# Second graph stage between two sums: state and messages summed by TensorE in PSUM, output bias by a three-row product, maximum and difference read from PSUM

**Profile.** One profiled execution on the slowest core, in us unless ns is written; L12 is line 12 of the kernel. 1 busy time (PEld: TensorE's weight loads), 2 busy tenths in 40 slices (PEclk: granted clock), 3 DMA queues, 4 the chain that ended last, 5 costly groups with the idle time before them and its releaser, 6 DMA issues. The chain is left out here.

```text
span 4826.5 us, 55642 instructions
## 1 busy us (share of the span) xinstructions
PE 3200.2 (66%) x12357; PEld 2382.7 (49%) x12357; DVE 3455.9 (72%) x5645; ACT 1660.6 (34%) x4307; POOL 3254.5 (67%) x2803
## 2 busy tenths in 40 slices
PE   6999999999825444434999344463444537777786
PEld 3444454444424444433898234453344427777542
DVE  7999999999976555554888455663556865555588
ACT  4666666666622111111555211121111332222144
POOL 4777777777646888887999777717777247777100
PEclk9999999999986555556999556686656766655798
DMA  3111111111043334444232100031000330000022
GB/s 109 46 46 44 45 42 45 45 45 45 25 114 79 59 60 59 59 66 76 77 80 77 17 7 7 7 101 22 7 7 7 81 82 7 7 7 7 8 73 65
DMA packets 399121, 224.56 MB, mean 47 GB/s; under 512 B 106218, under 2 KB 369198, under 8 KB 398978
## 3 DMA queue, kind: packets, MB, share of 16 engines
q1 hardware_dynamic: 279698, 203.40, 14.8%
q0 software_dynamic: 119296, 19.68, 6.8%
HBM read 158.12 MB, written 64.76 MB: 46 GB/s over the span
## 5 line engine op out<-in xcount | busy, mean ns | idle before, releaser
L1291 PE MATMUL ps<-arena 128*128 128x128 f32 x2976 | 655.0, 408 | 627.3 <-DVE arena L1803 569.7
L755 POOL DMA_INDIRECT extra<-x_t,srci x784 | 764.3, 975 | 260.5 <-issue 245.1
L1291 PEld LDWEIGHTS ps<-arena 128*128 128x128 f32 x2976 | 608.3, 311 | 664.2 <-issue 652.1
L1195 PE MATMUL ps<-edge_in,wl 17*128 17x512 f32 x784 | 702.0, 1073 | 18.2 <-DVE arena L1572 13.0
L739 POOL DMA_INDIRECT sums<-cmb,sidx x392 | 613.4, 1565 | 138.4 <-issue 116.4
L701 POOL DMA_INDIRECT xg<-in_x,xidx x392 | 480.1, 1225 | 213.6 <-issue 116.0
L688 POOL DMA_INDIRECT ft_t<-fts,fidx x392 | 507.4, 1294 | 143.4 <-issue 120.0
L1803 DVE TENSOR_TENSOR arena<-jmask,ps 128x1024 f32<-128x1024 f32 (+1 forms) x174 | 212.4, 1221 | 492.0 <-ACT ps L1001 483.9
L1820 DVE TENSOR_TENSOR arena<-arena,ps 128x128 f32 x1488 | 425.8, 286 | 186.1 <-DVE arena L1820 31.7
L1234 PE MATMUL ps<-arena 128*128 128x128 f32 x992 | 224.0, 417 | 443.8 <-DVE arena L1653 347.1
L755 POOL DMA_INDIRECT extra<-h_t,srci x392 | 369.9, 944 | 215.6 <-issue 210.8
(11 more groups left out here) (230 smaller groups left out, 5955.7 us busy)
## 6 DMA issues: line engine op xcount, KB each, us to landing
edge_in<-far_row SPq DMA_DIRECT2D x98, 256.0 KB
ain<-in_src_row SPq DMA_DIRECT2D x56, 448.0 KB, 3.8
sums<-zero SPq DMA_DIRECT2D x132, 144.0 KB, 3.0
arena<-rel_t SPq DMA_DIRECT2D x63, 256.0 KB, 4.0
x_t<-yout SPq DMA_DIRECT2D x28, 448.0 KB, 3.4
xin<-x_t SPq DMA_DIRECT2D x28, 448.0 KB, 4.5
extra<-x_t,srci POOLq DMA_INDIRECT x784, 2.3
ain<-x_t SPq DMA_DIRECT2D x28, 448.0 KB, 5.6
```

What stands on the lines that cost most here:

```text
L755: pool.indirect_dma_start(dy[:, t, :], None, table, bass.IndirectOffsetOnAxis(ap=srci[:, t:t + 1], axis=0)).then_inc(d_gathered[n % QUEUE] ...
L1195: last = pe.matmul(ps[k][:, h * ET:(h + 1) * ET], wl[:, (k * CH + h) * P:(k * CH + h + 1) * P], eft[b][:, :], start=True, stop=True)
L1291: last = pe.matmul(slot_sums(k, n)[:, j * P:(j + 1) * P], oneh[b][:, j * P:(j + 1) * P], placed[b][:, j * P:(j + 1) * P], start=True, stop ...
```

**Starting point.**

| | us |
|---|---|
| time, median of 3 (lowest, highest) | 4827.21 (4826.66, 4828.86) |
| the profiled execution's own time | 4828.34 |
| its span | 4826.5 |
| VectorE busy in the span | 3455.9 |
| TensorE busy in the span | 3200.2 |
| second stage: first sum of a tile (L1902) starts | 3770.68 |
| second stage: VectorE scales the last tile (L1974) from | 3932.59 |
| of the 60 us from 3800 to 3860: VectorE busy | 59.32 |
| the same 60 us: TensorE, ScalarE, GpSimd busy | 35.01, 23.68, 18.99 |
| the same 60 us: granted TensorE clock, as a share of full speed | 0.73 |

**Task.**

```python
    def _L2_gnn_ref(x, edge_index, eps1, w1a, b1a, w1b, b1b, eps2, w2a, b2a, w2b, b2b):
        def _gin_conv(x, src, dst, eps, wa, ba, wb, bb, n_nodes):
            agg = jax.ops.segment_sum(x[src], dst, num_segments=n_nodes)
            h = (1.0 + eps) * x + agg
            h = jax.nn.relu(h @ wa + ba) @ wb + bb
            return h
        ...
        h = jax.nn.relu(_gin_conv(x, src, dst, eps1, w1a, b1a, w1b, b1b, n))
        h = _gin_conv(h, src, dst, eps2, w2a, b2a, w2b, b2b, n)
        return jax.nn.log_softmax(h, axis=1)
    ...
    x = _layernorm(x + _L2_gnn_ref(x, edge_index, ...), axis=-1)
```

**Modification.** TensorE forms the turned sum of a tile itself, with two products into the same place in PSUM: the state times a scaled identity and the messages times the identity. The output bias, split into three bf16 parts, is a product of three rows of ones with three rows of bias, into which the second product adds. VectorE reads maximum and difference from PSUM. The lists are offset anew: ScalarE turns tile t+5 at step t, and VectorE works at the softmax of tile t+2. SyncE waits for TensorE's turn of a tile (`g_tps`) where it waited for VectorE's sum (`g_y`), and the late load moves ahead of the store.

```diff
@@ -249,6 +249,9 @@
         zz, yy, yT = (tile_of(k) for k in range(3, 6))
         yTs, hTs, exs, zcs = ([tile_of(5 + k), tile_of(9 + k)] for k in range(4))
         vvs = [vv[:, :], tile_of(13)]
+        own_ident = sb("own_ident", [P, P])[:, :]
+        out_bias, out_ones = sb("out_bias", [PARTS, P], BF16), sb("out_ones", [PARTS, P], BF16)
+        bias_part, bias_rest = sb("bias_part", [PARTS, PARTS, F], BF16), sb("bias_rest", [PARTS, 4, F])
         gate_set = [extra[:, 0:4 * UNIT], arena[:, (N_ACC + 1) * UNIT:(N_ACC + 5) * UNIT]]
         gates = [[t[:, a * UNIT:a * UNIT + W] for a in range(4)] for t in gate_set]
         rh, nn, zx, mT = (tile_of(k) for k in (14, 11, 12, 13))
@@ -310,6 +313,7 @@
             return ps[0] if n > TYPES_DONE and n % 2 else ps[2]
 
         w_mean, x1_folded, x1b_out = sem("w_mean"), sem("x1_folded"), pair("x1b_out")
+        bias_split = sem("bias_split")
         node_in, late_in, stored = pair("node_in"), pair("late_in"), pair("stored")
         v_done, s_own, s_xm, s_sq, s_ln, s_sd, y_done = (
             sem(n) for n in ("v_done", "s_own", "s_xm", "s_sq", "s_ln", "s_sd", "y_done"))
@@ -431,6 +435,7 @@
                                      .broadcast_to((P, 2, F, F)), ALU.mult)
 
         NODE_PHASES = 5
+        BIAS_MADE = 11
 
 
         node_loads = [[(xin, x), (ain, ft_t)], [(xin, sums[0]), (ain, sums[1]), (rin, sums[2])], [(xin, x2_t)],
@@ -528,14 +533,14 @@
                 sum_by_destination(ph - 2)
                 for t in range(NODE_TILES + 2):
                     if t + 2 < NODE_TILES:
-                        wait(g_y, NODE_TILES * (ph - 2) + t + 1)
+                        wait(g_tps if ph == 3 else g_y, NODE_TILES * (ph - 2) + t + 1)
                         load(t + 2)
                     n = t - 2
+                    if ph in late_loads and n + 1 >= 0 and n + 3 < NODE_TILES:
+                        wait(l_t, n + 2)
+                        load_late(n + 3)
                     if n < 0:
                         continue
-                    if ph in late_loads and n + 2 < NODE_TILES:
-                        wait(l_t, n + 1)
-                        load_late(n + 2)
                     wait(y_done, node_count(ph, 0, n) + 1)
                     sp.dma_start(rows(node_store[ph], 0, n), tiled(yout[n % 2][:, :])).then_inc(stored[n % 2], 16)
                 for b in range(2):
@@ -1106,13 +1111,13 @@
                 act.wait_ge(s_ln, n + 1)
                 act.activation(st[:, 3, :], st[:, 2, :], ACT.Exp, scale=-0.5).then_inc(s_sd, 1)
 
-            for t in range(-3, NODE_TILES):
-                gin_hidden(1, t + 2)
-                gin_turned(1, t + 3)
-                gin_exp(t + 1)
+            for t in range(-5, NODE_TILES):
                 gin_square(t)
-                gin_ln(t + 1)
+                gin_exp(t + 2)
                 gin_factor(t)
+                gin_ln(t + 2)
+                gin_hidden(1, t + 4)
+                gin_turned(1, t + 5)
             sum_by_destination(2)
 
             def gru(i, c):
@@ -1342,11 +1347,19 @@
                 if not 0 <= t < NODE_TILES:
                     return
                 n = NODE_TILES * q + t
-                pe.wait_ge(g_y, n + 1)
                 if t:
                     pe.wait_ge(g_tsb, n)
+                if q:
+                    wait_loaded(pe, 3, 0, t)
+                else:
+                    pe.wait_ge(g_y, n + 1)
                 for g in range(PACKS):
-                    last = pe.transpose(ps[0][:, g * P:(g + 1) * P], yy[:, g * P:(g + 1) * P], ident)
+                    o, pack = ps[0][:, g * P:(g + 1) * P], slice(g * P, (g + 1) * P)
+                    if q:
+                        pe.matmul(o, xin[t % 2][:, pack], own_ident, start=True, stop=False)
+                        last = pe.matmul(o, acc[:, t * W + g * P:t * W + (g + 1) * P], ident, start=False, stop=True)
+                    else:
+                        last = pe.transpose(o, yy[:, pack], ident)
                 last.then_inc(g_tps, 1)
 
             def gin_hidden(q, t):
@@ -1367,10 +1380,12 @@
                 hidden = hTs[t % 2]
                 pe.wait_ge(g_hsb, n + 1)
                 if t:
-                    pe.wait_ge(g_o, n)
+                    pe.wait_ge(l_zc if q else g_o, t)
                 for g in range(PACKS):
-                    last = pe.matmul(ps[2][:, g * P:(g + 1) * P], hidden[:, g * P:(g + 1) * P], bd[2 * q + 1][:, :],
-                                     start=True, stop=True)
+                    o = ps[2][:, g * P:(g + 1) * P]
+                    if q:
+                        pe.matmul(o, out_ones[:, :], out_bias[:, :], start=True, stop=False)
+                    last = pe.matmul(o, hidden[:, g * P:(g + 1) * P], bd[2 * q + 1][:, :], start=not q, stop=True)
                 last.then_inc(g_ops, 1)
 
             def gin(q):
@@ -1381,6 +1396,8 @@
 
             gin(0)
             sum_by_destination(1)
+            pe.wait_ge(bias_split, BIAS_MADE)
+            wait_sums(pe, 1)
             gin(1)
             sum_by_destination(2)
 
@@ -1763,6 +1780,32 @@
                     expand(0, n)
                 expand_steps(dve, step)
 
+            def split_bias():
+
+                b = prm[0:PARTS, A_B2B:A_B2B + F]
+                part = lambda k: bias_part[:, k, :]
+                rest = lambda k: bias_rest[:, k, :]
+                at = lambda k: ident[0:PARTS, k:k + 1]
+                dve.memset(out_ones[:, :], 1.0).then_inc(bias_split, 1)
+                dve.tensor_scalar(own_ident, ident, prm[:, A_EPS2:A_EPS2 + 1], None, ALU.mult).then_inc(bias_split, 1)
+                dve.tensor_copy(part(0), b).then_inc(bias_split, 1)
+                dve.wait_ge(bias_split, 3)
+                dve.tensor_tensor(rest(0), b, part(0), ALU.subtract).then_inc(bias_split, 1)
+                dve.wait_ge(bias_split, 4)
+                dve.tensor_copy(part(1), rest(0)).then_inc(bias_split, 1)
+                dve.wait_ge(bias_split, 5)
+                dve.tensor_tensor(rest(1), rest(0), part(1), ALU.subtract).then_inc(bias_split, 1)
+                dve.wait_ge(bias_split, 6)
+                dve.tensor_copy(part(2), rest(1)).then_inc(bias_split, 1)
+                dve.tensor_scalar(rest(2), part(0), at(0), None, ALU.mult).then_inc(bias_split, 1)
+                dve.wait_ge(bias_split, 8)
+                dve.scalar_tensor_tensor(rest(3), part(1), at(1), rest(2), ALU.mult, ALU.add).then_inc(bias_split, 1)
+                dve.wait_ge(bias_split, 9)
+                dve.scalar_tensor_tensor(rest(2), part(2), at(2), rest(3), ALU.mult, ALU.add).then_inc(bias_split, 1)
+                dve.wait_ge(bias_split, 10)
+                dve.tensor_copy(out_bias[:, :].rearrange("p (j f) -> p j f", f=F),
+                                rest(2).unsqueeze(1).broadcast_to((PARTS, PACK, F))).then_inc(bias_split, 1)
+
             def sum_by_destination(k):
                 base = SLOT_GROUPS * k
                 typed = k == DST_PASSES - 1
@@ -1847,6 +1890,7 @@
                               relj[:, 0:slot_count].unsqueeze(2).broadcast_to((P, slot_count, PACK)),
                               ALU.is_equal).then_inc(mask_done, 1)
             sum_by_source()
+            split_bias()
 
 
             def first_pair(i, c, g):
@@ -1932,13 +1976,14 @@
                     return
                 if t:
                     dve.wait_ge(l_zc, t)
-                gin_out(1, t)
-                dve.tensor_reduce(st[:, 6, :], slots(zz), AX, ALU.max).then_inc(l_max, 1)
+                out = slots(ps[2][:, 0:W])
+                dve.wait_ge(g_ops, NODE_TILES + t + 1)
+                dve.tensor_reduce(st[:, 6, :], out, AX, ALU.max).then_inc(l_max, 1)
                 dve.wait_ge(l_max, t + 1)
                 if t >= 2:
                     dve.wait_ge(l_t, t - 1)
                     dve.wait_ge(l_ex, t - 1)
-                dve.tensor_tensor(slots(zcs[t % 2]), slots(zz), over(st[:, 6, :]), ALU.subtract).then_inc(l_zc, 1)
+                dve.tensor_tensor(slots(zcs[t % 2]), out, over(st[:, 6, :]), ALU.subtract).then_inc(l_zc, 1)
 
             def gin_sum(t):
                 if not 0 <= t < NODE_TILES:
@@ -1975,15 +2020,14 @@
                                   ALU.mult).then_inc(y_done, 1)
 
             wait_sums(dve, 1)
-            for t in range(-3, NODE_TILES + 1):
-                gin_ahead(1, t + 3)
+            for t in range(-2, NODE_TILES + 1):
                 gin_scale(t - 1)
-                gin_softmax(t + 1)
                 if t < NODE_TILES:
                     gin_centre(t)
-                gin_sum(t + 1)
+                gin_softmax(t + 2)
                 if t < NODE_TILES:
                     gin_squares(t)
+                gin_sum(t + 2)
             sum_by_destination(2)
```

**Effect.** New time over old: 1.0097, so slower.

The changed kernel takes 4871.43 us, median of 6 executions (4869.65 to 4877.99), against 4826.93 us for the kernel before on the same chip. The medians differ by 44.5 us; the ratio is 1.0097, 95% interval 1.0084 to 1.011: slower.

What follows compares the result with a forecast made beforehand. A loop within one second-stage tile was to set the pace: nine tiles lose 37 us, the fill ends 12 us later, the last four give back 4 us; 45 us slower, 4872 us, 8 in 10 between 4842 and 4892.

Steps and rivals of the forecast that it cites:

- a loop through load, turn, copy and square: Second stage between the sums: tile t+5's load waits for tile t's store, closing within one tile, about 15.5 us.
- the nine tiles: Second stage, tiles whose load stands behind a store: nine times 4 us, 37 us lost.
- the fill: Start of the second stage: deeper by two tiles with dearer turns, ends about 12 us later.
- the last tiles: Last four tiles of the second stage, free of loads: give back 4 us.
- VectorE would be relieved: Second stage: state-and-message sum, 1.91 us, and bias addition, 1.08 us, leave VectorE; alone, about 8.4 us a tile.
- The length of the loop: Second stage, one scaling to the next: steps together 14.4 to 17.4 us, some overlapping, taken as about 15.5 us.
- The clock was forecast slow at the turn: TensorE in the second stage: idle during the load, so the slow clock is likely; turn 3.7 to 6.6 us.
- The turn is dearer as a product: TensorE, second stage: seven transposes become fourteen full products, twice 3.32 us at the slow clock or twice 1.83 us fast.
- The way to the other side: Second stage: loads early enough, TensorE at fast clock, 8.9 us a tile, kernel near 4808 us; faster by over 0.2%: 0.14.

**Why the prediction came out right, and where its terms were off.**

The kernel was forecast at 4872 us and took 4871.4 us. The mechanism that it named, a loop through load, turn, copy and square that closes within one tile, is the one that the runs show. That the number came within 0.6 us is luck: the terms for the nine tiles and the fill were each almost 4 us too small, the term for the last tiles was 4 us too small on the other side, and the medians differ by some 5 us less than the stage of the profiled executions.

**The main cause.** In the changed kernel SyncE issues the load of tile t+5 only after the store of tile t, and ScalarE copies the turned tile t+5 before it squares tile t+1. Between one scaling and the next therefore lie a store's issue, a load, a turn, a copy, a square, two sums and the scaling, one after the other: 15.99 us a tile on average where a tile had taken 11.44, nearly all of it VectorE's. Nine tiles pass through it, 40.9 us. This is shown at both ends. With only SyncE's list changed, the stores (and the late loads with them) moved behind the loads of the state, nine tiles took 88.5 us instead of 143.9 and the kernel 4816.9 us. With ScalarE's copy and relu one tile later, and the loads left as they were, nine tiles took 91.7 us and the kernel 4824.9 us. In that second run the store stood ahead of the load as before, so it is the two orders together that close the ring.

**VectorE would be relieved: right, and in nine tiles it brought nothing.** The prediction took two operations off VectorE, the sum of state and messages and the addition of the bias, and held a tile possible in 8.4 us. VectorE's whole busy time fell by 45.5 us, but in nine tiles it idled 74.4 us ahead of the sum of the squares: 8.3 us of idle time and 7.7 us of work make the 16.0.

**The length of the loop: 15.5 us forecast, 15.99 measured.** The forecast had summed the steps to 14.4 to 17.4 us and let some overlap; none did: in a tile of 15.17 us the chain of waits passes through every step in turn. The load took 4.9 us to land (forecast 5.1). The turn took 4.8 to 6.2 us (forecast 3.7 to 6.6). The clock was forecast slow at the turn: in that tile TensorE had been idle for 3.26 us, pairs of products start 0.43 us apart from 3870.1 to 3872.8 us, with a granted clock of 0.50, and 0.22 us apart from 3873.1 us on, with 0.98, so the engine starts at 1.2 GHz and comes up to 2.4 GHz within the turn. In the slowest turns, of 6.2 us, nearly all of it ran at the low level (granted clock 0.52 from 3853.5 to 3859.7 us). The Trainium skill, in "TensorE: Matmul & The Clock Gate", section "HAM oscillation — how this bites in real kernels", describes a kernel in which a wait for DMA in each tile makes the next tile start with the slow clock. The trace agrees: the granted clock over the nine tiles was 0.80 on average, and 0.92 with the stores moved and the wait gone. In the kernel before it was lower still, 0.72, where TensorE idled for 4.3 to 5.4 us ahead of the turns from 3810 to 3844 us, waiting for VectorE's sum; so the clock by itself is not what made the changed kernel slower.

**The turn is dearer as a product.** At the slow clock, seven transposes took 1.76 us in the kernel before (granted clock 0.50). Seven products with the identity took 3.16 us where the state's product was left out (granted clock 0.53), and fourteen 4.8 to 6.2 us, in most turns with part of them at the fast clock. Leaving the state's seven out, so that the output lacks the node's own state, took 2.9 us off each of nine tiles and 28.2 us off the kernel, but a tile still took 13.09 us: the ring stays closed. The Trainium skill, in "Perfetto Trace Analysis", section "Transposes", advises to use a transpose and not a standard matmul for a transposition. The trace agrees: 1.76 against 3.16 us.

**The nine tiles: 37 us forecast, 40.9 measured**, for the loop was half a us longer than assumed.

**The fill: 12 us forecast, 15.7 measured.** From the end of the message sums to the first scaling 43.6 us pass instead of 27.9. TensorE was busy 43.23 of the 45 us from 3771 to 3816 us, so here its work is the limit. The forecast named both causes, dearer turns and a lead two tiles deeper, but gave no sum for its 12 us. With the state's products left out of the turn the fill took 32.9 us, 10.7 less, so the larger part lies with the products.

**The last four tiles: 4 us given back in the forecast, 8.1 measured.** They took 29.2 us instead of 37.3. The four steps took 7.74, 9.02, 6.40 and 6.00 us, and 10.23, 10.43, 10.43 and 6.20 us before. In the first two VectorE still has its whole list, and its shorter work counts once no load is left to wait for: it was busy 7.65 us of the 7.74. That gives 3.9 us, what the forecast had. The third gives 4.0 us more for another reason: with the lead one tile deeper the last softmax is already done, so VectorE is busy for 4.66 us there and for 9.62 us before. The same deeper lead makes the fill longer.

The three together are 48.5 us where the forecast had 45, and the start of the stage lies 1.0 us later: 49.5 us at the last scaling of the profiled executions, whose times differ by 52.8 us. The medians differ by 44.5 us. The changed kernel's executions spread from 4869.65 to 4881.13 us, and no step of the stage is to be charged with the rest.

**The way to the other side** that the prediction named, loads in time, TensorE at full clock, a tile in 8.9 us and a kernel of 4808 us, did not come about, but with the stores moved it nearly did: single tiles of 8.65 us, a mean of 9.83, and 4816.9 us, 12 us less than the kernel before. The mean is above 8.9 for two reasons. At a granted clock of 1.00 two tiles together take 18.41 us, 9.2 each, and in two of the nine the clock falls: one with TensorE busy for 13.00 us of 13 had a granted clock of 0.74 and took 12.9 us. The removal of work was sound; the order of the lists around it cost more than it brought.

**The bias made ready once:** the eleven small operations on VectorE run from 2227.4 to 2229.5 us, 0.15 to 0.23 us each, and cannot be seen in the time.

**What to carry to other kernels.**

When one engine's list is moved ahead by some tiles, check every list that feeds it for the same lead: here a load that stood behind a store in one list, and a copy that stood ahead of the store's producer in another, closed a ring within one tile, 15.99 us long, a sum of latencies that no engine's busy time showed. The sign in this profile was an engine that was busy throughout and now idles once per tile by a constant amount, while another engine idles the same number of times for a DMA. Either cut opened the ring; moving the stores added no new wait for ScalarE's relu and was 8.0 us the better of the two.

**What the runs showed of the hardware beyond that.**

Some of VectorE's busy time in the kernel before is waiting for GpSimd. Its operation with a scalar, two tensors and 896 columns has three lengths. It took 1.09 to 1.15 us while GpSimd was idle, 2.06 to 2.09 us in the middle of the stage before, and 1.49 us after (start us, us, engine, line, operation; idle before; the first pair before, the second after):

```profile
3860.14 2.08 POOL L778 TENSOR_TENSOR extra<-extra,ain 128x896 f32<-128x896 f32 x1 [5.28 <-DVE extra L1941]
3861.09 2.08 DVE L1960 SCALAR_TENSOR_TENSOR xm<-st,vv 128x896 f32<-128x896 f32 x1
...
3864.02 2.14 POOL L786 TENSOR_TENSOR extra<-extra,st 128x896 f32<-128x896 f32 x1 [9.23 <-ACT st L1096]
3865.63 1.49 DVE L2005 SCALAR_TENSOR_TENSOR xm<-st,vv 128x896 f32<-128x896 f32 x1
```

GpSimd's operation ends at 3862.22 us in the first pair and VectorE's at 3863.17, 0.95 us later; in the second pair 3866.16 and 3867.12 us, 0.96 us apart. VectorE's operation starts at quite different points of GpSimd's, yet ends the same time behind it. This holds throughout the stage in all five kernels: each of the 96 VectorE operations on 896 columns with two inputs in SBUF that started while a GpSimd operation was running ended 0.93 to 0.98 us after it. Among them is the scaling (L1974) of three late tiles, 1.29 us instead of 1.08. Operations with one tensor input (the sums and maxima) and the one that read PSUM kept to 1.07 to 1.09 us beside GpSimd. It goes the other way round too: in the changed kernel GpSimd's operation of L786 took 1.71 us where no such VectorE operation was running at its start, and 2.14 to 2.16 us where it started 0.5 us after VectorE's scaling (spans on GpSimd are rough). So in this stage such operations of the two engines behave as if the later one waited for the earlier.

In the kernel before two operations a tile were held up so, L1960 by 1.0 us and L1902 by 0.9 us: 1.9 of the 11.44 us that count as VectorE's busy time. Of the 3.7 us by which VectorE's busy time a tile fell in the change, about 1.5 us is such waiting and 2.2 us is work taken out. A busy engine is not always a working one.

With SyncE's stores moved behind the loads, the tiles took 8.65, 9.76, 8.65, 12.90, 8.66, 12.77, 8.66, 9.75 and 8.66 us, in a loop whose steps are all alike. The two longest have a lower granted clock, 0.74 and 0.77; those of 9.76 and 9.75 us had 1.00. What makes the clock fall in just these two tiles stays open.
